# One bank for the small products, value sums of two groups in one bank, and slot places on GpSimd, in an attention and mixture-of-experts kernel

### Which function is being tuned?

```python
# attention on layernorm(x); x is (8, 512, 128), 16 heads of 8
xw  = einsum('bhtd,hde->bhte', x_h, w_att_val)
att = softmax(einsum('bhte,bhse->bhts', xw, x_h) / sqrt(8))
o   = einsum('bhts,bhsd->bhtd', att, (x @ wv_w.T + wv_b) by head)
x   = x_in + o @ out_w.T + out_b
# experts on layernorm(x); E = 8, K = 2, CAP = 512, H = 512
logits = relu(x @ rw1 + rb1) @ rw2 + rb2
vals, ids = top_k(logits, 2);  probs = softmax(vals)
pos  = cumsum(one_hot(ids), axis=0) - 1        # place of each copy in its expert
keep = pos < CAP                               # later ones are dropped
disp[ids, pos] += x * keep                     # rows sent to the experts
eo   = relu(disp @ ew1 + eb1) @ ew2 + eb2      # per expert
y    = eo[ids, pos] * (probs * keep)           # gathered, weighed, two copies summed
```

### Which lines change?

There are six edits.

1. The value sums of two groups (8 heads) go into one bank. Each head's weights are 25 columns wide with 16 zero columns before or after, so that a group's 9 rows land at rows 0 to 8 or 16 to 24 of its 32. The copy of the bank by ScalarE and the four transposes behind it (`avT`) come once for two groups, 16 times in all in place of 32.
2. All small products go through bank 7 while the groups run, with their own semaphores. The score products have three banks to themselves and the plain products three, where they had four with small ones among them. Before and after the groups the small products turn over idle banks as well.
3. For batches 0 to 5 the slot places are worked out on GpSimd, from a copy of the ranks that ScalarE makes; VectorE keeps them for batches 6 and 7. The gate weights of all batches move to GpSimd as well.
4. The two copies of a token are ordered by expert, and the expert regions lie in DRAM in falling order. The last batch's lower copies, which alone can go to expert 0, are sent first; expert 0's rows are loaded when they have landed, and expert 1's when all have.
5. A batch is dispatched in pieces of 2, 3 and 3 rows instead of 2 per group; after the groups batch 5 goes in 5 and 3, batch 6 in one piece.
6. Expert 0 makes its four hidden products before the transposes of expert 1, and `y` shares memory with `q`.

```diff
-ACT_BANKS, BANK_ACC, DVE_BANKS = 3, 3, 4
+VSTEP = 25
+ACT_BANKS, BANK_ACC, DVE_BANKS, BANK_LIGHT = 3, 3, 3, 7
 SMALL = [
-    (0, 0, "qv", "act", 1, 1), (0, 2, "logit", "dve", -2, 0), (0, 4, "avT", "dve", 0, 0), (0, 6, "oT", "act", -1, 0),
-    (1, 0, "out", "dve", -1, 0), (1, 2, "zT", "act", 2, 0), (1, 4, "avT", "dve", 0, 0), (1, 6, "qv", "act", 2, 0),
+    (0, 0, "qv", "act", 1, 1), (0, 2, "logit", "dve", -2, 0), (0, 4, "avT", "dve", 0, 0), (0, 6, "oT", "act", -1, 0),
+    (1, 0, "out", "dve", -1, 0), (1, 2, "zT", "act", 2, 0), (1, 6, "qv", "act", 2, 0),
...
-    (3, 0, "hid", "act", -1, 2), (3, 2, "hid", "act", -1, 3), (3, 4, "avT", "dve", 0, 0), (3, 4, "rank", "dve", -2, 0),
+    (3, 0, "hid", "act", -1, 2), (3, 2, "hid", "act", -1, 3), (3, 4, "rank", "act", -2, 0),
     (3, 6, "logT", "act", -1, 0),
 ]
+def pieces(b, g):
+    if b == NB:
+        table = {0: [(3, range(0, 5))], 1: [(3, range(5, 8))]}
+    elif b == NB + 1:
+        table = {0: [(3, range(0, 8))]}
+    else:
+        table = {1: [(3, range(0, 2))], 2: [(3, range(2, 5))], 3: [(3, range(5, 8))]}
+    return [(behind, rows) for behind, rows in table.get(g, []) if b - behind >= 0]
...
             def values(G, st):
+                n, b = G % 2, G // GB
                 if st == 0:
-                    need(pe, av_out, G)
-                    pe.wait_ge(act_read, act_turn("qv", G // GB, 1))
+                    if n == 0:
+                        need(pe, av_out, G // 2)
+                    pe.wait_ge(light_act, light_reads("qv", G // GB, 1))
                 for h in range(HG):
-                    mm = pe.matmul(acc[32 * h:32 * h + D + 1, :], va[G // GB % 3][:, st, HG * (G % GB) + h, :],
-                                   probs[:, st, h, :], start=(st == 0), stop=(st == TT - 1))
+                    at = VSTEP * (HG * (G % GB) + h) + 16 * (1 - n)
+                    mm = pe.matmul(acc[32 * h:32 * h + VSTEP, :], va[b % 3][:, st, at:at + VSTEP], probs[:, st, h, :],
+                                   start=(n == 0 and st == 0), stop=(n == 1 and st == TT - 1))
...
-            def small(name, reader, i, part):
-                if reader == "act":
-                    need(pe, act_read, act_turn(name, i, part) - ACT_BANKS)
-                    bank = act_bank(name, i, part)
-                else:
-                    need(pe, dve_read, dve_turn(name, i, part) - DVE_BANKS)
-                    bank = dve_bank(name, i, part)
+            def small(name, i, part):
+                bank = light_bank(name, i, part)
+                _, at, _, former = LIGHT[name, i, part]
+                if at > BANK_ACC and at != BANK_LIGHT:
+                    pe.wait_ge(dve_read, len(DVE_TURN))
+                if former:
+                    pe.wait_ge(light_act if former[0] == "act" else light_dve, former[1])
...
             rows_T(0, 0)
-            first(0, 0, (0, 1))
+            first(0, 0, range(HC))
             rows_T(1, 1)
-            first(0, 0, (2, 3))
...
+            sp.wait_ge(lower_out, 16 * TT)
             rows(0, 0)
+            sp.wait_ge(rec_out[(NB - 1) % RECS], rows_in((NB - 1) % RECS, True))
             rows(1, 1)
...
+            def work_out_places(k):
+                pool.wait_ge(light_act, light_reads("rank", k))
+                # ten small operations on GpSimd: pos, taken, over (two), address,
+                # slot_e, three halving sums, and the conversion to int32
...
-                if live(b - 3, NB):
-                    dispatch(b - 3, range(2 * g, 2 * g + 2))
+                if live(b - 3, NB - 2) and g == 0:
+                    work_out_places(b - 3)
+                for behind, rows in pieces(b, g):
+                    dispatch(b - behind, rows)
                 if live(b - 2, NB) and g == 3:
-                    destinations(b - 2)
-            dispatch(NB - 1, range(2 * TT))
+                    gates(b - 2)
+            dispatch_last(NB - 1, 0)
+            dispatch_last(NB - 1, 1)
```

More of the change, by code:

```diff
@@ L94, in small_uses @@
         if (at_g, at_j) == (g, j):
-            i = G - 1 if name == "avT" else b + ahead
-            if live(i, NG if name == "avT" else NB) and not apart(name, i, part):
+            i = G // 2 - 1 if name == "avT" else b + ahead
+            if live(i, NG // 2 if name == "avT" else NB) and not apart(name, i, part):
                 uses.append((name, reader, i, part))
     for at_g, at_j, name, reader, ahead, part in SMALL_APART:
-        if (at_g, at_j) == (g, j) and apart(name, b + ahead, part):
+        last_but_one = (name, at_g) == ("rank", 1)
+        if (at_g, at_j) == (g, j) and apart(name, b + ahead, part) and (name != "rank" or last_but_one == (b == NB)):
             uses.append((name, reader, b + ahead, part))
@@ L124, in turns @@
             for name, reader, i, part in small_uses(G, j):
[L125 to L130, removed]
+                bank = (BANK_LIGHT if 0 <= G < NG else BANK_LIGHT - len(light) % (DVE_BANKS + 1) if G >= NG
+                        else (len(light) + 3) % (ACT_BANKS + 1) if len(light) % (ACT_BANKS + 1) else BANK_LIGHT)
+                read[reader] += 1
+                light[name, i, part] = len(light) + 1, bank, read[reader], used.get(bank)
+                used[bank] = reader, read[reader]
+    return act, dve, light
+ACT_TURN, DVE_TURN, LIGHT = turns()
 def act_turn(name, i, part=0):
@@ L139, in dve_turn, with light_turn, light_reads @@
     return DVE_TURN[name, i, part] + 1 if i >= 0 else 0
+def light_turn(name, i, part=0):
+    return LIGHT[name, i, part][0] if i >= 0 else 0
+def light_reads(name, i, part=0):
+    return LIGHT[name, i, part][2] if i >= 0 else 0
+EARLY = sum(len(small_uses(G, j)) for G in range(FIRST, 0) for j in range(SLOTS))
 def half(i):
@@ L192, in build @@
         q = [sb(f"q{i}", [P, TT, C]) for i in range(2)]
-        va = [sb(f"va{i}", [P, TT, NH, D + 1]) for i in range(3)]
+        va = [sb(f"va{i}", [P, TT, 16 + NH * VSTEP]) for i in range(3)]
         stage = sb("stage", [P, 2, 2, TT, 2, D], BF16)
@@ L221, in build @@
         pick = sb("pick", [P, 2, TT, 1])
+        best = sb("best", [P, TT, NE])
+        pick_s = sb("pick_s", [P, 2, TT, 1])
+        share = sb("share", [P, 2, TT])
+        other = sb("other", [P, 2, TT])
         chosen = sb("chosen", [P, 2, TT, NE])
@@ L245, in build @@
         hT = [sb(f"hT{i}", [P, HC, CAP]) for i in range(2)]
-        y = [sb(f"y{i}", [P, TT, C]) for i in range(2)]
+        y = q
         f_y = [probs[:, c // 2, 2 * (c % 2):2 * (c % 2) + 2, :].rearrange("p k (t c) -> p k t c", t=TT)
@@ L529, in _ @@
                         values(G, (j - 3) // 2)
-                    for use in small_uses(G, j):
-                        small(*use)
+                    for name, reader, i, part in small_uses(G, j):
+                        small(name, i, part)
             def rows_T(e, r):
@@ L574, in _ @@
             pe.wait_ge(act_read, len(ACT_TURN))
+            for reader, done in (("act", light_act), ("dve", light_dve)):
+                pe.wait_ge(done, sum(use[1] == reader for G in range(FIRST, LAST) for j in range(SLOTS)
+                                     for use in small_uses(G, j)))
             pe.wait_ge(dve_read, len(DVE_TURN))
-            pe.wait_ge(av_out, NG)
+            pe.wait_ge(av_out, NG // 2)
             rows_T(0, 0)
-            first(0, 0, (0, 1))
+            first(0, 0, range(HC))
             rows_T(1, 1)
-            first(0, 0, (2, 3))
             expert(1, 1)
@@ L711, in _ @@
             for i in range(3):
-                ins = v.memset(va[i][:, :, :, D:D + 1], 1.0)
+                v.memset(va[i][:, :, 0:16], 0.0)
+                for t in range(TT):
+                    heads = va[i][:, t, 16:].rearrange("p (h c) -> p h c", c=VSTEP)
+                    v.memset(heads[:, :, D + 1:VSTEP], 0.0)
+                    ins = v.memset(heads[:, :, D:D + 1], 1.0)
             ins.then_inc(dve_c, 1)
@@ L721, in _, with read_heads @@
             v.tensor_tensor(bo_row[:, :], acc[:, 0:C], bo_raw[:, :], ALU.add).then_inc(dve_c, 1)
[L723 to L733, removed]
+            def read_heads(n):
+                b, part = n // 2, n % 2
+                t4 = light_bank("avT", n).rearrange("p (t h q c) -> p t q h c", t=TT, h=HG, q=2)
+                need(v, light_dve, light_reads("avT", n - 1))
+                v.wait_ge(light_full, light_turn("avT", n))
+                v.reciprocal(inv_sum[:, :, :, :].rearrange("p t (q h) c -> p t q (h c)", q=2), t4[:, :, :, :, D])\
+                    .then_inc(inv_q, 1)
+                v.wait_ge(inv_q, n + 1)
+                if part == 0:
+                    need(v, light_full, light_turn("oT", b - 1))
+                for q in range(2):
+                    at = 2 * HG * part + HG * q
+                    ins = v.tensor_tensor(o_tok[:, :, at:at + HG, :], t4[:, :, q, :, 0:D],
+                                          inv_sum[:, :, HG * q:HG * q + HG, :].broadcast_to([P, TT, HG, D]), ALU.mult)
+                ins.then_inc(light_dve, 1)
```

(78 more changed lines are left out.)

154 lines of the change are left out of this document (86 added, 68 removed).

### Where does the old version spend its time?

How to read it: one execution, slowest core, us unless ns; L and a number is a source line. 1 busy time by engine, 2 the same in 40 slices (tenths; PEclk the granted TensorE clock), 3 DMA queues, 4 the chain that set the end, 5 groups by cost and what they waited for, 6 DMA issues and landing times.

```text
span 557.3 us, 9764 instructions
## 1 busy us (share of the span) xinstructions
PE 483.8 (87%) x3039; PEld 171.2 (31%) x3039; DVE 424.6 (76%) x1023; ACT 350.2 (63%) x676; POOL 312.0 (56%) x677
## 2 busy tenths in 40 slices
PE   4699999999999999999999999999997601999920
PEld 2132222223322322332232233222223201677720
DVE  3899999988998999999999999989914330344463
ACT  2028888888788888788888887888795200322200
POOL 5966444645365667758775764873451773245540
PEclk9999999999999999999999999999999755999975
DMA  6346444466464536433342534243110002245258
GB/s 204 59 75 139 127 112 99 101 118 134 105 96 99 125 90 111 80 64 67 63 77 46 96 64 77 37 84 58 21 23 2 4 6 59 55 129 152 73 185 301
DMA packets 127915, 50.39 MB, mean 90 GB/s; under 512 B 105961, under 2 KB 120001, under 8 KB 127864
## 3 DMA queue, kind: packets, MB, share of 16 engines
q1 hardware_dynamic: 123064, 44.82, 37.5%
q0 software_dynamic: 3072, 2.52, 1.5%
q10 hardware_dynamic: 1728, 2.43, 1.2%
HBM read 13.64 MB, written 14.78 MB: 51 GB/s over the span
## 4 chain that ended last, share of the span: by engine, by line
PE 76%; POOL 5%; DMA 5%; issue 4%; DVE 4%; ACT 3%; SPq 2%; POOLq 0%; ACTq 0%; DVEq 0%
PE ps L445 21%; PE ps L424 16%; PE ps L435 12%; PE ps L546 5%; PE ps L560 5%; PE ps L489 5%; PE ps L451 4%; POOL dispatched_rows L1139 3%; PE ps L479 3%; ACT probs L612 2%; PE ps L484 2%; PE ps L493 1%; PE ps L498 1%; DMA probs<-expert_rows 1%; DMA x_all<-in_L_attn_x_dram 1%
## 5 line engine op out<-in xcount | busy, mean ns | idle before, releaser
L873 DVE TENSOR_REDUCE neg_max<-ps 128x1 f32<-128x512 f32 x512 | 323.2, 681 | 24.5 <-PE ps L435 22.3
L612 ACT ACTIVATE probs<-ps 128x512 f32<-128x512 f32 x512 | 276.7, 602 | 51.9 <-PE ps L424 50.9
L445 PE MATMUL ps<-probs,va 128*9 128x512 f32 x1024 | 133.9, 595 | 0.2 <-ACT probs L612 0.2
L435 PE MATMUL ps<-ks,qs 64*128 64x512 bf16 x512 | 127.1, 388 | 0.7 <-DVE neg_max L873 0.4
L424 PE MATMUL ps<-qm,ks 64*128 64x512 bf16 x512 | 119.5, 386 | 3.2 <-ACT probs L612 1.2
L424 PEld LDWEIGHTS ps<-qm,ks 64*128 64x128 bf16 x512 | 31.0, 93 | 172.6 <-ACT probs L612 141.0
L1139 POOL DMA_INDIRECT dispatched_rows<-rec,slot x64 | 64.2, 1003 | 29.1 <-issue 27.4
L1075 POOL TENSOR_SCALAR qa<-neg_max 128x16 bf16<-128x16 f32 x32 | 8.4, 263 | 99.8 <-DVE neg_max L873 99.8
L1180 POOL DMA_INDIRECT expert_rows<-y,meta x32 | 31.4, 982 | 40.5 <-DVE y L938 34.7
L435 PEld LDWEIGHTS ps<-ks,qs 64*128 64x128 bf16 x512 | 34.8, 96 | 22.1 <-DVE neg_max L873 15.8
L489 PE MATMUL ps<-yT,rw_s 128*128 128x512 f32 x64 | 37.2, 673 | 0.8 <-ACT yT L643 0.8
(11 more groups left out here) (140 smaller groups left out, 533.9 us busy)
## 6 DMA issues: line engine op xcount, KB each, us to landing
expert_rows<-blank SPq DMA_DIRECT2D x16, 256.0 KB, 2.9
w<-in_L_ffn_ew_dram SPq DMA_DIRECT2D x16, 256.0 KB, 3.2
probs<-expert_rows SPq DMA_DIRECT2D x16, 256.0 KB, 4.4
dispatched_rows<-blank SPq DMA_DIRECT2D x4, 520.0 KB, 3.1
rec_l<-dispatched_rows SPq DMA_DIRECT2D x8, 260.0 KB, 3.9
x_all<-in_L_attn_x_dram SPq DMA_DIRECT2D x8, 256.0 KB, 4.6
out_dram<-probs ACTq DMA_DIRECT2D x8, 256.0 KB, 4.8
dispatched_rows<-rec,slot POOLq DMA_INDIRECT x64, 2.2
```

The lines of the kernel that those rows point to most:

```text
L435: pe.matmul(dve_bank("plain", X, 2 * u + i), qs[X % 2][head, pair, tt * P:(tt + 1) * P], ks[X % 4][head, pair, :], start=True, stop=True). ...
L445: mm = pe.matmul(acc[32 * h:32 * h + D + 1, :], va[G // GB % 3][:, st, HG * (G % GB) + h, :], probs[:, st, h, :], start=(st == 0), stop=(s ...
L612: act.activation(probs[:, st, 2 * pair + i, :], act_bank("exp", G, 2 * j + i), ACT.Exp, scale=SCALE).then_inc(act_read, 1)
L873: v.tensor_reduce(neg_max[X % 2][:, pair, tt, i, :], dve_bank("plain", X, 2 * u + i), AXIS.X, ALU.max, negate=True).then_inc(dve_read, 1)
```

### How fast was the old version?

| quantity | before |
|---|---|
| median of 3 runs | 561.48 us (559.53 to 562.16) |
| profiled execution, its own time | 559.02 us |
| its span | 557.3 us |
| TensorE products busy | 483.8 us (87%) |
| VectorE busy | 424.6 us (76%) |
| ScalarE busy | 350.2 us (63%) |
| GpSimd busy | 312.0 us (56%) |
| TensorE's share of the chain that ended last | 76% |

### What happened to the run time?

Run time went down by 1.1%.

The changed kernel takes 554.98 us (median of 4 runs, 553.66 to 555.61) against 561.62 us for the kernel before in the same session. The ratio is 0.9886, with a 95% interval of 0.9854 to 0.9917: faster by 1.1% (0.8% to 1.5%), where 2.2% were forecast. The profiled execution took 554.65 us, its span 552.9 us, against 559.02 and 557.3 before.

A forecast was written before the change was run, and what follows sets the result against it. The prediction took TensorE to bound the groups and GpSimd the stretch behind them, with the experts a solid TensorE chain. Sum: 561.5 - 7 - 6 + 1 = 549.5, stated as 549 us, range 541 to 557.

The forecast's parts named there:

- its two gains: In the groups 7 us from fewer transposes on TensorE, and behind the groups 6 us from earlier dispatch.
- the one behind the groups: Between the groups and expert 0, where GpSimd sets the time: an earlier load of expert 0's rows, 6 us gained.
- four upper copies would no longer stand before expert 0: Last batch's dispatch: four transfers fewer before expert 0's rows load, 4 x 1.28 = 5.1 us.
- GpSimd's wait for statistics: Behind the groups: three more transfers of batch 5 may fall into GpSimd's 7.45 us wait, up to 3.8 us.
- the earlier start carry to the end: In the experts, a solid chain on TensorE: an earlier start was to reach the kernel's end in full.
- the 7 us counted for the groups: In the groups: 9.3 us of transposes leave TensorE, less possible stalls from three plain banks and one small bank; 7 us gained.
- TensorE's 99.8% busy time: In the groups: products busy 99.84 and 99.54 us of two 100 us stretches, so TensorE sets the time.
- 16 x 0.58 = 9.3 us of transposes: In the groups: 16 of 32 sets of four transposes go, at 0.58 us each, and leave the limiting engine.
- VectorE's side work at three banks: In the groups: stalls TensorE about 0.4 us a group, 13 us over 32, giving about 563 us; chance of slower 0.05.
- the forecast 1 us: At the kernel's start: VectorE has more memsets to do, perhaps 1 us lost.

### Why the time fell by half of what was forecast

**The direction was right, and the measured time lies in the range.** The forecast was 549 us in a range of 541 to 557, and 555.0 was measured, a gain of 6.6 us where 12.5 were forecast. Of its two gains the prediction had the one behind the groups right and missed nearly all of the other; the range was wide enough to hold that.

**The main cause of the gain is the dispatch of the last batch, and its step held.** The prediction said that four upper copies would no longer stand before expert 0, for 5.1 us. With expert 0 waiting again for all copies, and nothing else put back, the changed kernel took 560.32 us, a ratio of 0.9994 (0.9975 to 1.0014) to the kernel before. By the ratios this wait is worth 1.08% or 6.0 us (0.9886 against 0.9994), by the medians 5.3. In the trace, the stretch from the last exponential to the load of expert 0's rows shrank from 43.4 to 36.7 us, and the wait holds 4.8 us of that. The other 1.9 fit transfers that moved into GpSimd's wait for statistics (7.45 us before, 2.24 after), which no run tried alone. The prediction counted 6 us for both; it was 6.7.

Some of this came back later, where the prediction had the earlier start carry to the end: from that load to the end of the span it was 89.9 us before (557.3 - 467.38) and is 91.7 now (552.9 - 461.24). This repeats in its kind: the three kernels with the old order in expert 0 took 89.9 to 90.3 us, the five with the new one 90.5 to 92.2. Expert 0's four products now stand together, so TensorE has none left to cover expert 1's copy and stands for 0.73 us in each of the five. The two final transfers took 6.48 and 6.65 us in place of 5.59 and 6.18, but over all profiles they took 5.33 to 6.48 and 6.18 to 6.65, so most of that is variation. The span thus fell by 4.4 us: 6.7 less before the load, 1.8 more behind it, and groups that end 0.5 later. The medians fell by 6.6, with an interval of 4.7 to 8.2 by the ratios; what lies between the two single profiles and the medians no trace shows.

**The step that failed is the 7 us counted for the groups.** The prediction took TensorE's 99.8% busy time as the proof that TensorE alone sets the time, so that 16 x 0.58 = 9.3 us of transposes would leave the limit, and set 2 us aside for the banks. The groups, measured from the first exponential to the last, got 1.5 us shorter (385.0 to 383.5) and, beginning 2 us later, ended 0.5 us later than before. Two things were mis-sized:

- The pairing alone, in the old banks, took 4.7 us off the time and 5.7 off the groups, not 9.3. TensorE's busy time holds waiting: with row maxima over 384 of 512 columns, 549 in place of 681 ns each, the changed kernel's groups shrank by 13.5 us, and in the batches after the first the same 2220 products counted as busy for 323.24 us in place of 332.69. The Trainium skill warns on its page Perfetto Trace Analysis, section Identifying the Most-Contended Engine, that the busy share of matmuls is not a good measure of how close a kernel is to the best it could do, and gives as the reason that pipelined instructions look smaller in the trace. The trace agrees that the share misleads; what it shows here is waiting that counts as busy, 9.4 us of it.
- The rest was given back. With the wait for all copies put back the changed kernel took 560.32 us, and the kernel with the pairing alone 555.64: 0.78% or 4.4 us apart by the ratios, clear of both intervals (0.9975 to 1.0014 and 0.9894 to 0.9939). The changed kernel's groups end 5.9 us later than with the pairing alone (424.5 against 418.6). Of that, 4.0 us are there when the second batch begins, 1.7 as a later first exponential and 2.3 as a longer first batch, and only 1.9 us come in the seven batches behind. With the places put back on VectorE the groups still ended at 424.0 us, so the places are not the cause. What is left between that kernel and the pairing alone are the three plain banks with the single small bank, a new wait at the start (below), the gate work on GpSimd, and the new order of the transfers.

**In the steady groups the banks make TensorE wait, at little cost here.** Weight loads of plain products waited 29.5 us for maxima from 50 to 400 us, against 5.5 before and 3.5 with the pairing alone; with the small products, which used to share these banks and waited too, it is 32.1 against 20.3 and 16.7. The row maxima are 16.7% of the chain that ended last, before 1.4%. That a bank less for VectorE can cost time is shown by the kernel before with three of them, at unchanged work: 582.6 us, 22 us more, with the maxima at 12.7% of the chain. There the small products shared the three banks. In the changed kernel, which gives them a bank of their own, the seven batches after the first are only 1.9 us longer than with the pairing in four banks. How this splits between the third plain bank and the single small bank was not tried by itself. The prediction feared VectorE's side work at three banks; with the places put back on it VectorE had 1.4 to 1.7 us more of it in 100 us, and the time did not change (0.9893 against 0.9886).

**At the start the forecast 1 us came from another place, and was larger.** The added memsets of `va` fit in VectorE's wait for the input (its next statistics start at 12.20 us, before at 12.21). But the first exponentials start 2.0 us later, and those of the second batch 4.2 us later (87.10 and 82.89). The pairing in the old banks, with the same memsets, starts its first at 39.3. Two causes show in the traces. One is the plain banks: the first projection products of the second batch (L534, L479 in the kernel before) start at 37.46 us, before at 36.29, and with four plain banks and two score banks at 36.53. The other is a wait that the change adds. The first three score products now wait until ScalarE has read all small products ahead of the groups, so the first of them starts 2.9 us behind the start of those projections (before 2.3), released by ScalarE's copy of `va`. In the changed kernel, and then in the one with four plain banks, which has this wait too and starts its exponentials at 40.1:

```profile
40.39 0.61 PE L475 MATMUL ps<-qm,ks 64*128 64x512 bf16 x2 [0.32 <-ACT va L703]
```

```profile
39.47 0.61 PE L475 MATMUL ps<-qm,ks 64*128 64x512 bf16 x2 [0.32 <-ACT va L703]
```

The first batch itself took 46.1 us in the changed kernel, but 43.9 before, 43.8 with the pairing in the old banks, and 44.4 with shorter maxima (each the distance between the first exponentials of the first two batches). TensorE begins it at the lower of its two clock levels. The profiles of these two kernels give a granted clock of 1.00 from the start on, though the same products last longer at first, so the level is read from durations: the same four projection products, twice, in the kernel before and then in the changed one.

```profile
36.36 2.00 PE ps L479 x4
39.14 1.12 PE ps L479 x4
```

```profile
37.53 2.02 PE ps L534 x4
41.46 2.00 PE ps L534 x4
```

Two other profiles have the clock itself. First the kernel with the wait for all copies put back, whose groups are those of the changed one, then the one with shorter maxima:

```profile
40.00:46.00 6.00, 5.68 (x20) 2.09 (x19) 3.37 (x6) 3.52 (x9) 0.00 (x0) 0.50 0.00 0
46.00:48.00 2.00, 1.86 (x15) 0.40 (x13) 2.00 (x4) 1.85 (x4) 1.26 (x4) 0.82 0.71 131
```

```profile
40.00:46.00 6.00, 5.90 (x30) 1.56 (x28) 3.83 (x9) 4.77 (x11) 3.19 (x9) 0.91 0.62 69
```

The granted clock (third column from the right) is 0.50 up to 46 us in the first, which is the 1.2 GHz level, and 0.91 over the same stretch in the second. Where VectorE frees the banks sooner, more products reach TensorE while the clock is at the lower level (20 against 14 from 26 to 34 us), and it is at 2.4 GHz some 5 us earlier. The Trainium skill says, on the page TensorE: Matmul & The Clock Gate, Part 1, that the slow clock is the default and that activity releases it. These rows agree in that the clock starts at 0.50 and rises while TensorE works. No run parts the late rise of the clock from the waits at the banks.

### What carries over to other kernels?

A busy share of 99% on TensorE doesn't say that work taken from it comes off the time, as part of that time can be waiting on a neighbour: here 9.3 us of transposes gave 5.7. Look at which engines share the chain that ended last, and compare the busy time of the same products over two runs; the sum of waits says less, as the weight loads of plain products waited 26 us longer here than with the pairing alone, and seven batches were 1.9 us longer. When a change takes a PSUM bank from the hand-over to another engine, price the bank first: in the kernel before, the fourth bank for VectorE was worth 22 us. Price the start of the stage by itself as well, and every wait that the new order of banks needs there: two thirds of what the groups lost here against the pairing alone was lost before the second batch. At the end of a serial stage, ask which part of the last transfers the next stage truly needs, and send that part first: this gave 5 to 6 us for one moved wait.

### What did the runs show of the hardware that was not expected?

- One PSUM bank less in a hand-over can cost far more than engine load suggests. The kernel before with 3 in place of 4 banks for VectorE, then 90.5% busy from 150 to 250 us, lost 22 us; the changed kernel with 2 in place of 3 for ScalarE, then 79.7% busy in the same stretch, took 24 us more than with three (579.4 against 555.0), though VectorE got the bank that ScalarE lost. In the changed kernel three plain banks, with the small products kept out of them, cost far less: 1.9 us in seven batches, with all else that differs from the pairing alone.
- A row maximum over 384 of 512 columns takes 549 ns against 681 for all, so 25% fewer columns save 19% of the time.
- The same 2220 products of TensorE count as busy for 332.69 us with row maxima of 681 ns and for 323.24 us with maxima of 549 ns, both at a granted clock of 1.00.
- The granted clock that a profile gives can be wrong at the start: in the kernel before it reads 1.00 for the first 40 us, while the same four projection products take 2.00 us at 36.36 and 1.12 us at 39.14.
